# A four-layer conditioned feed-forward chain: warp planes by tap, router on x, one more half tile per expert block, a shorter norm

## The edit

- Hats, products and columns of the warp (H, M, C) are laid out in planes by tap: each tap's values for all pixels lie together. The product of 3x3 taps, written to nine neighbours before, goes to nine planes; the sums of rows and columns read planes. The two reductions over columns of a pair of images become two adds of planes.
- The router's product is taken of x (four small products beside the attention's) and its result is then weighted by the attention, two products with four columns. The transposed attended rows (four products and a copy) are dropped.
- The last three tiles of each block's list are half tiles, where two were. When a list has more full tiles than fit before them, the plan covers the last full tile with two half tiles.
- The adapter's norm: (x - mean) * gamma and then * rstd + beta, four operations that need rstd only in the second pair.
- The `ORDER` strings of all engines are other strings (not shown).

```diff
--- before.py
+++ after.py
@@ -55,6 +55,7 @@
 VIRT = 2 * EXP
+HALVES = EXP - 1
@@ -71,7 +72,8 @@
 C_STEP, C_SCALE = C_LOW8 + VIRT * VIRT, C_LOW8 + VIRT * VIRT + VIRT
-C_TILE, C_BASE = C_SCALE + 3, C_SCALE + 3 + max(NTILE)
+C_TILE, C_LATE = C_SCALE + 3, C_SCALE + 3 + max(NTILE)
+C_BASE = C_LATE + max(NTILE)
 CCONST = C_BASE + NBK * (EXP + 1)
@@ -106,88 +108,88 @@
 ORDER = {
...
 }
@@ -217,7 +219,7 @@
-    return P if TFIRST[TBLOCK[n] + 1] - n <= 2 else TILE
+    return P if TFIRST[TBLOCK[n] + 1] - n <= HALVES else TILE
@@ -561,7 +563,7 @@
         ET = XTA[:, TT * P:2 * TT * P]
-        C1T = sb("c1_T", TT * D)
+        XR = sb("x_router", TT * EXP)
         C1 = sb("c1", TT * D)
@@ -827,24 +831,24 @@
                         win = ap(V, shift[k] + a * IWIN, [[WLEN, NG], [WY, TAP], [1, TAP]])
-                        hy = ap(H, HY + (a * PX + k) * NG * TAP, [[TAP, NG], [0, TAP], [1, TAP]])
-                        out3 = ap(M, k * NG * TAP * TAP, [[TAP * TAP, NG], [TAP, TAP], [1, TAP]])
+                        hy = ap(H, HY + (a * PX + k) * NG, [[1, NG], [0, TAP], [QPX, TAP]])
+                        out3 = ap(M, k * NG, [[1, NG], [IPX, TAP], [IPX * TAP, TAP]])
                         ins = v.tensor_tensor(out3, win, hy, ALU.mult)
                     yield from ch.spaced(ins)
-                    col = C[:, (a % 2) * IPX * TAP:(a % 2 + 1) * IPX * TAP]
-                    row = lambda k: ap(M, k, [[TAP, IPX * TAP]])
+                    col = ap(C, (a % 2) * IPX, [[2 * IPX, TAP], [1, IPX]])
+                    row = lambda k: ap(M, k * IPX * TAP, [[IPX, TAP], [1, IPX]])
                     yield from ch.spaced(v.tensor_tensor(col, row(0), row(1), ALU.add))
...
                     if a % 2:
-                        both = C[:, :]
-                        hx = ap(H, (a - 1) * IPX * TAP, [[1, 2 * IPX * TAP]])
+                        both = ap(C, 0, [[2 * IPX, TAP], [1, 2 * IPX]])
+                        hx = ap(H, (a - 1) * IPX, [[QPX, TAP], [1, 2 * IPX]])
                         yield from ch.spaced(v.tensor_tensor(both, both, hx, ALU.mult))
+                        yield from ch.spaced(v.tensor_tensor(C[:, 0:2 * IPX], C[:, 0:2 * IPX], C[:, 2 * IPX:4 * IPX], ALU.add))
                         if a == 1:
                             after(dve, E["c0"], 16 * QI * GJ * q)
-                        for b in (0, 1):
-                            o = ap(W, (a - 1 + b) * IPX, [[NG * GI, GJ], [1, GI], [GI, NG]])
-                            v.tensor_reduce(o, ap(C, b * IPX * TAP, [[GI * NG * TAP, GJ], [NG * TAP, GI], [TAP, NG], [1, TAP]]),
-                                            AX.X, ALU.add).then_inc(E["part"], 1)
+                        o = ap(W, (a - 1) * IPX, [[NG * GI, 2 * GJ], [1, GI], [GI, NG]])
+                        term = lambda off: ap(C, off, [[GI * NG, 2 * GJ], [NG, GI], [1, NG]])
+                        v.tensor_tensor(o, term(0), term(4 * IPX), ALU.add).then_inc(E["part"], 2)
@@ -1004,13 +1008,20 @@
                 zd = ap(pl, PL_Z + VIRT * TILES, [[VIRT, TILES], [1, VIRT]])
-                ins = v.tensor_tensor(zt, ap(cst, C_TILE, [[1, TILES], [0, VIRT]]), ap(pl, PL_IN, [[0, TILES], [1, VIRT]]), ALU.is_ge)
+                split = col(PL_S, 1)
+                yield from ch.spaced(v.tensor_scalar(split, col(PL_IN + EXP - 1, 1), float(TILES - HALVES), None, ALU.is_gt))
+                late = cst[:, C_LATE + max(NTILE) - TILES:C_LATE + max(NTILE)]
+                yield from ch.spaced(v.scalar_tensor_tensor(col(PL_L, TILES), late, split, cst[:, C_TILE:C_TILE + TILES],
+                                                            ALU.mult, ALU.add))
+                ins = v.tensor_tensor(zt, ap(pl, PL_L, [[1, TILES], [0, VIRT]]), ap(pl, PL_IN, [[0, TILES], [1, VIRT]]), ALU.is_ge)
                 yield from ch.spaced(ins)
...
                 yield from ch.spaced(v.tensor_tensor(zt, zt, ap(cst, C_STEP, [[0, TILES], [1, VIRT]]), ALU.mult))
-                v.scalar_tensor_tensor(col(PL_R, TILES), cst[:, C_TILE:C_TILE + TILES], float(TILE), col(PL_R, TILES),
-                                       ALU.mult, ALU.add)
+                ins = v.scalar_tensor_tensor(col(PL_R, TILES), col(PL_L, TILES), float(TILE), col(PL_R, TILES), ALU.mult, ALU.add)
+                yield from ch.spaced(ins)
+                second = col(PL_R + TILES - HALVES + 1, 1)
+                v.scalar_tensor_tensor(second, split, float(P), second, ALU.mult, ALU.add)
                 yield from ch.spaced(v.tensor_reduce(col(PL_E, TILES), zt, AX.X, ALU.add))
@@ -1071,17 +1082,19 @@
                 yield
+                dve.wait_ge(E["b_yv"], q + 1)
+                dve.wait_ge(E["gb2"], 16 * QI * (q + 1))
+                for u in range(TT):
+                    cu = CB[:, u * D:(u + 1) * D]
+                    ins = v.scalar_tensor_tensor(cu, cu, mv[:, 2 * u:2 * u + 1], GB2[:, 2 * u * D:(2 * u + 1) * D],
+                                                 ALU.subtract, ALU.mult)
+                yield from ch.spaced(ins)
                 dve.wait_ge(E["b_pow"], q + 1)
-                dve.wait_ge(E["b_yv"], q + 1)
-                for u in range(TT):
-                    ins = v.tensor_scalar(CB[:, u * D:(u + 1) * D], CB[:, u * D:(u + 1) * D], mv[:, 2 * u:2 * u + 1],
-                                          mv[:, 2 * TT + u:2 * TT + u + 1], ALU.subtract, ALU.mult)
-                yield from ch.spaced(ins)
-                dve.wait_ge(E["gb2"], 16 * QI * (q + 1))
-                gam = ap(GB2, 0, [[2 * D, TT], [1, D]])
-                bet = ap(GB2, D, [[2 * D, TT], [1, D]])
-                yield from ch.spaced(v.tensor_tensor(tile3(CB[:, :]), tile3(CB[:, :]), gam, ALU.mult))
-                v.tensor_tensor(tile3(CB[:, :]), tile3(CB[:, :]), bet, ALU.add).then_inc(E["b_ln"], 1)
+                for u in range(TT):
+                    cu = CB[:, u * D:(u + 1) * D]
+                    ins = v.scalar_tensor_tensor(cu, cu, mv[:, 2 * TT + u:2 * TT + u + 1],
+                                                 GB2[:, (2 * u + 1) * D:(2 * u + 2) * D], ALU.mult, ALU.add)
+                ins.then_inc(E["b_ln"], 1)
@@ -1238,7 +1251,7 @@
                     after(act, E["part"], QI * (q - 1) + 2 * half + 2)
-                    tap = lambda k: ap(H, k + half * QPX // 2 * TAP, [[QPX * TAP, 2], [TAP, QPX // 2]])
+                    tap = lambda k: ap(H, k * QPX + half * QPX // 2, [[QPX * TAP, 2], [1, QPX // 2]])
                     th = ap(T, half * QPX // 2, [[QPX, 2], [1, QPX // 2]])
@@ -1279,6 +1292,7 @@
                 s.activation(AT[0:ADIM, 0:QT], A1[0:ADIM, 0:QT], ACT.Tanh, bias=attb[0:ADIM, :]).then_inc(E["a_tanh"], 1)
+                s.copy(XR[:, :], A1[:, QT:QT + TT * EXP]).then_inc(E["a_xr"], 1)
                 yield
@@ -1289,10 +1303,9 @@
                 yield
-                act.wait_ge(E["a_cp"], q + 1)
-                s.copy(C1T[:, :], A1[:, :]).then_inc(E["a_cT"], 1)
-                for u in range(TT):
-                    yield
+                for u in range(TT):
+                    if u:
+                        yield
                     act.wait_ge(E["a_rows"], TT * q + u + 1)
@@ -1460,9 +1473,14 @@
                                      start=(d == 0), stop=(d == NDB - 1))
+                for u in range(TT):
+                    for d in range(NDB):
+                        last = te.matmul(A1[:, QT + u * EXP:QT + (u + 1) * EXP], XTA[:, d * QT + u * P:d * QT + (u + 1) * P],
+                                         router[:, d * EXP:(d + 1) * EXP], start=(d == 0), stop=(d == NDB - 1))
                 last.then_inc(E["a_att"], 1)
...
                 pe.wait_ge(E["a_tanh"], q + 1)
+                pe.wait_ge(E["a_xr"], q + 1)
                 te.matmul(A1[:, 0:QT], attv[0:ADIM, :], AT[0:ADIM, 0:QT], start=True, stop=True).then_inc(E["a_score"], 1)
@@ -1471,17 +1489,9 @@
                 pe.wait_ge(E["a_eT"], q + 1)
-                for d in range(NDB):
-                    for u in range(TT):
-                        last = te.matmul(A1[:, d * QT + u * P:d * QT + (u + 1) * P], X[:, u * D + d * P:u * D + (d + 1) * P],
-                                         ET[:, u * P:(u + 1) * P], start=True, stop=True)
-                last.then_inc(E["a_cp"], 1)
-                yield
-                pe.wait_ge(E["a_cT"], q + 1)
-                for u in range(TT):
-                    for d in range(NDB):
-                        last = te.matmul(A1[:, u * EXP:(u + 1) * EXP], C1T[:, d * QT + u * P:d * QT + (u + 1) * P],
-                                         router[:, d * EXP:(d + 1) * EXP], start=(d == 0), stop=(d == NDB - 1))
+                for u in range(TT):
+                    last = te.matmul(A1[:, u * EXP:(u + 1) * EXP], ET[:, u * P:(u + 1) * P], XR[:, u * EXP:(u + 1) * EXP],
+                                     start=True, stop=True)
                 last.then_inc(E["a_lg"], 1)
@@ -1672,6 +1682,7 @@
     cc[:, C_TILE:C_TILE + max(NTILE)] = np.arange(max(NTILE))
```

(71 more changed lines are left out.)

86 lines of the change are left out of this document (17 added, 69 removed).

## What the kernel has to compute

```python
def warp(X, dx, angle):                # bilinear warp of each of 128 images, 64 x 256, by rotation and shift
    ...
    return gather(iy0, ix0)*(wy0*wx0) + gather(iy0, ix1)*(wy0*wx1) + gather(iy1, ix0)*(wy1*wx0) + gather(iy1, ix1)*(wy1*wx1)

def attend(hidden, W1, b1, v, prompt_type_ids):
    scores = tanh(hidden @ W1 + b1) @ v
    p = softmax(where(mask, scores[:, None, :], -1e30))
    return (p @ hidden) / cnt[..., None]

def experts(x, w1, b1, w2, b2, wr, br):   # E=4 experts, the best K=2 of each row; D=256, H=1024
    logits = x @ wr + br
    topk_vals, topk_idx = top_k(logits, 2)
    gates = softmax(topk_vals)
    ...
    return sum over the two chosen of gates * (gelu(x @ w1[e] + b1[e]) @ w2[e] + b2[e] + offset[e])

def adapter(h, ids, W1, b1, W2, b2, gamma, beta):
    x = h + relu(h @ W1[ids] + b1[ids]) @ W2[ids] + b2[ids]
    return (x - mean(x)) * rsqrt(var(x) + 1e-5) * gamma[ids] + beta[ids]

x = x + bitlinear_ffn(warp(x))            # rows quantised to 8 bits, weights to -1, 0, 1
x = x + experts(attend(x))
x = x + sparse_freq_mix(adapter(x))
x = x + gated_bitlinear_ffn(x @ W[category] + b[category])
```

## Where the time went without the edit

| what | value |
|---|---|
| time, median of 3 (lowest, highest) | 2786.11 us (2775.46, 2790.3) |
| the profiled execution: own time, span | 2795.15 us, 2793.2 us |
| busy: PE, DVE, ACT, POOL | 2206.7, 1942.3, 1700.3, 978.7 us |
| chain that ended last, by engine | PE 29%, DVE 29%, issue 14%, DVEq 6%, DMA 6%, SPq 5%, ACT 5% |
| adapter norm, L1077, L1083, L1084 (DVE busy) | 36.5, 22.1, 22.1 us |
| L1052, scalar_tensor_tensor on 128x256, mean | 480 ns |
| w_hat on ACT, written three apart (L1243), and w_t, contiguous (L1246), both 128x512, mean | 903 ns, 617 ns |

### Its profile

One profiled execution on the slowest core, in us unless ns is written; L12 is line 12 of the kernel. 1 busy time (PEld: TensorE's weight loads), 2 busy tenths in 40 slices (PEclk: granted clock), 3 DMA queues, 4 the chain that ended last, 5 costly groups with the idle time before them and its releaser, 6 DMA issues.

```text
span 2793.2 us, 51201 instructions
## 1 busy us (share of the span) xinstructions
PE 2206.7 (79%) x12308; PEld 1691.9 (61%) x12308; DVE 1942.3 (70%) x7924; ACT 1700.3 (61%) x2791; POOL 978.7 (35%) x1092
## 2 busy tenths in 40 slices
PE   4003498885988588888998888889888889999975
PEld 2002277663776466666676666667666668788753
DVE  3447666688877677777787888878887776543444
ACT  0013355565777467675767777777767766776652
POOL 0123333434333443344344454344444440310110
PEclk9555599996999799999999999999999999999987
DMA  4542334335344345444444454545445445545431
GB/s 150 218 143 64 102 110 124 119 105 153 96 142 118 115 146 150 131 133 139 133 147 128 138 147 137 165 139 161 136 142 152 140 137 152 169 155 168 147 114 55
DMA packets 293876, 378.58 MB, mean 136 GB/s; under 512 B 127138, under 2 KB 236615, under 8 KB 278604
## 3 DMA queue, kind: packets, MB, share of 16 engines
q1 hardware_dynamic: 262576, 299.64, 35.5%
q0 software_dynamic: 28672, 68.21, 8.7%
q10 hardware_dynamic: 2332, 7.47, 0.7%
HBM read 292.53 MB, written 74.24 MB: 131 GB/s over the span
## 4 chain that ended last, share of the span: by engine, by line
PE 29%; DVE 29%; issue 14%; DVEq 6%; DMA 6%; SPq 5%; ACT 5%; POOL 1%; another core or an unknown queue 1%; ACTq 0%; POOLq 0%
DVE w_prod L832 8%; PE bank L1537 8%; PE bank L1521 8%; DVEq L823 5%; DMA w_win<-in_windows,w_idx 3%; PE bank L1415 3%; PE bank L1421 2%; SPq L678 2%; DVE front_tile_stats L884 2%; DVE hidden_front L880 1%; PE bank L1403 1%; DVE w_cols L836 1%; DVE w_cols L837 1%; PE bank L1409 1%; PE bank L1591 1%
## 5 line engine op out<-in xcount | busy, mean ns | idle before, releaser
L1159 POOL DMA_INDIRECT w_win<-in_windows,w_idx x512 | 518.7, 1013 | 703.3 <-DMA w_win<-in_windows,w_idx 499.6
L832 DVE TENSOR_TENSOR w_prod<-w_win,w_hat 128x36 f32<-128x36 f32 x4096 | 522.4, 196 | 287.7 <-issue 279.6
L1537 PE MATMUL bank<-moe_w,moe_hidden_T 128*128 x2688 | 678.3, 394 | 22.5 <-DVE moe_y L1032 18.1
L1521 PE MATMUL bank<-moe_xT,moe_w_tile 128*128 128x256 f32 (+1 forms) x3008 | 676.3, 369 | 8.5 <-ACT moe_xT L1318 8.4
L1521 PEld LDWEIGHTS bank<-moe_xT,moe_w_tile 128*128 128x128 f32 x3008 | 537.9, 197 | 89.9 <-ACT moe_xT L1318 12.6
L1537 PEld LDWEIGHTS bank<-moe_w,moe_hidden_T 128*128 128x128 f32 x2688 | 503.0, 196 | 112.2 <-issue 46.9
L1335 ACT ACTIVATE moe_hidden_T<-bank,moe_b 128x256 f32<-128x256 f32 (+1 forms) x752 | 295.4, 446 | 200.8 <-PE bank L1521 167.0
L1335 ACT ACT_TABLE_LOAD x145 | 186.0, 1283 | 75.4 <-PE bank L1521 64.4
L1179 POOL DMA_INDIRECT moe_in_sorted<-c,rows x128 | 134.8, 1053 | 253.2 <-DVE rows L971 92.0
L1193 POOL DMA_INDIRECT moe_y_back<-moe_out_sorted,rows_back x128 | 125.9, 984 | 260.8 <-DVE rows_back L1042 105.1
L1415 PE MATMUL bank<-L_w_ternary,q1T_front 128*128 128x512 fp8e4 x256 | 88.3, 431 | 103.0 <-DVE hidden_front L880 89.4
(11 more groups left out here) (257 smaller groups left out, 4033.1 us busy)
## 6 DMA issues: line engine op xcount, KB each, us to landing
moe_w_tile<-in_moe_w SPq DMA_DIRECT2D x94, 1024.0 KB
L_cond_W<-in_L_cond_W SPq DMA_DIRECT2D x128, 256.0 KB
adapters<-in_adapter SPq DMA_DIRECT2D x128, 192.5 KB
moe_x<-moe_in_sorted SPq DMA_DIRECT2D x74, 256.0 KB
moe_out_sorted<-moe_y SPq DMA_DIRECT2D x74, 256.0 KB
gamma_beta<-in_gamma_beta SPq DMA_DIRECT2D x128, 128.0 KB
w_win<-in_windows,w_idx POOLq DMA_INDIRECT x512
moe_in_sorted<-moe_w_tile SPq DMA_DIRECT2D x8, 1024.0 KB, 12.5
```

What stands on the lines that cost most here:

```text
L832: ins = v.tensor_tensor(out3, win, hy, ALU.mult)
L1159: gp.indirect_dma_start(out=V[:, g_ * WLEN:(g_ + 1) * WLEN], out_offset=None, in_=t["windows"], in_offset=bass.IndirectOffsetOnAxis(ap=idx ...
L1521: last = te.matmul((H0, H1)[r % 2][:, (f % FPU) * TILE:(f % FPU) * TILE + width(n)], W1[n % 3][:, d * F + f * P:d * F + (f + 1) * P], XT[: ...
L1537: last = te.matmul(Y[:, u * D:(u + 1) * D], hT[:, (f % (2 * FPU)) * TILE + u * P:(f % (2 * FPU)) * TILE + (u + 1) * P], ap(moe2, weight + ...
```

## Forecast, written ahead of the run

The prediction took VectorE as the tighter bound in the middle and TensorE as setting the end after 2200 us. VectorE's 45 us and 30 us from shorter chains gave 2786 - 75 = 2711; it predicted 2710 us, range 2630 to 2790.

## On the chip

The edit saved 3.8% of the run time.

The changed kernel takes 2681.5 us (median of 9; 2671.8 to 2687.52) where the kernel before took 2788.79 (median of 10 beside it): a ratio of 0.9615, 95% interval 0.9596 to 0.9634, or 107 us less. The profiled execution took 2684.31 us.

The account below looks back on a forecast made before the run.

Parts of the forecast that it names:

- shorter expert and router chains: Expert and router chains, which set the last 600 us: shortening them gives 30 us more; lists should also start earlier.
- the norm: Adapter's norm on VectorE: its four passes, at 480 ns for each 256 columns, give about 20 us.
- VectorE is the tighter of the two in the middle: From 1700 to 2200 us: VectorE busy 402 of 500 us, TensorE 438, but VectorE also loses idle time before warp products.
- The 280 us of idle time ahead of the warp's products: Ahead of the warp products: VectorE loses 280 us of idle time ending with "issue", making it tighter than TensorE.
- TensorE's work: Expert tiles and router: ten more half tiles save about 75 us, 80 with transposes; the router change saves 20 net.
- VectorE's operations: Warp and norm on VectorE: 20 us of gain, or 68 if spaced writes cost nothing; 45, the mean, is counted.
- Row sums: Warp sums on VectorE, 384 elements read as neighbours instead of three apart: 256 sums at 130 ns less, 33 us.
- the two adds of columns: Warp on VectorE: two adds in place of two reductions give some 15 us more.
- The products' spaced writes: Warp on VectorE: 4096 products write 36 elements far apart, costing 12 ns each, 50 us in all.
- the case that would make the kernel slower: Spaced writes cost 30 ns or more each, 120 us of VectorE against 68 saved; near 2830 us; chance slower 0.13.
- ScalarE's hats: Warp hats on ScalarE, no longer written three apart: about 50 us less, off the path.

## Review

### Why the time came out as predicted, and for which reason it did

The forecast was 2710 us within 2630 to 2790, faster, and the time is 2681.5. The direction and the range held; the sum behind them named the wrong main cause. It added 45 us from cheaper VectorE operations and 30 us from shorter expert and router chains, and left the other issue order out. The operations on VectorE that it counted gave little or no time and the order decided what the others gave, so that the total came within 30 us is largely luck.

**The main cause.** The gain comes from the new issue order together with operations that fit it. All changed operations in the old order gave 0.5% (ratio 0.9947 to the kernel before, 2787.5 us); the new order with all the old operations lost 0.5% (1.0050, 2813.0 us); together they give 3.85% (0.9615, 2681.5 us). Step by step in the new order, as ratios to the kernel before:

| in the new order | ratio (95%) | step |
|---|---|---|
| all old operations | 1.0050 (1.0025 to 1.0074) | |
| and the router on x | 0.9838 (0.9808 to 0.9869) | -2.1% |
| and the norm in four operations | 0.9690 (0.9647 to 0.9734) | -1.5% |
| and the third half tile | 0.9593 (0.9551 to 0.9634) | -1.0% |
| and the warp in planes (the changed kernel) | 0.9615 (0.9596 to 0.9634) | none measurable |

In the old order the same router is worth nothing (0.9997). With the warp in planes the third half tile is worth 0.6% (0.9679 with two half tiles).

**How the order acts.** Each profile splits into VectorE's busy time and the rest, in which it waits. The last column is the sum of the busy times of VectorE's groups (one for each line and tile of the kernel) less its own busy time, which is what instructions of different groups overlap:

| kernel | span us | VectorE busy | not busy | overlap |
|---|---|---|---|---|
| before | 2793.2 | 1942.3 | 851 | 138 |
| router on x, old order | 2795.3 | 1944.9 | 850 | 138 |
| all changed operations, old order | 2787.4 | 1908.1 | 879 | 145 |
| old operations, new order | 2810.7 | 1844.1 | 967 | 232 |
| and the router on x, new order | 2726.7 | 1846.6 | 880 | 234 |
| the changed kernel | 2682.4 | 1802.1 | 880 | 253 |
| the changed kernel, VectorE's steps grouped by thread within each eight | 2998.5 | 1912.7 | 1086 | 151 |
| all changed operations, old order, VectorE's steps dealt out over the threads within each sixteen | 3344.2 | 1824.1 | 1520 | 218 |

The overlap goes with the order and hardly with the operations: 138 to 145 us in the old order, 232 to 253 in the new, 151 where the new one's steps were grouped again, 218 where the old one's were dealt out. So the order takes some 100 us off VectorE's busy time (98 with the old operations, 106 with the changed ones). It does so by putting steps of other threads between a step and the one that waits for it: instructions that start 0.02 to 0.05 us after the end of the one in front number 1,621 with the changed operations in the old order and 522 in the new; most others start some 0.08 to 0.09 us before that end. It pays only if each step finds its operands there. With the old router and norm VectorE waited 86 us for the router's product and 60 for the norm's power, and the 98 us won were gone. With the router on x the first of these waits fell to 2 us, and the time by 2.1%. The norm's first pair no longer needs the power; the wait for it fell from 61 to 32 us in the kernel that has the norm and the router of the change. These 29 us can be part of the norm's 1.5%, some 41 us; how much of it they make isn't shown.

**The steps of the forecast.**

- "VectorE is the tighter of the two in the middle", so less work there gives time: not borne out in this form. The profiles fit it: from 200 to 2000 us VectorE's busy time is the same before and after (1382 and 1392 us), with 12% more instructions in it, and the warp ends 296 us earlier. But the new order with the old operations took 98 us off VectorE and ended its warp 202 us earlier, and the kernel was 0.5% slower. Laying the warp out by pixel again made VectorE 32 us busier, and no time was lost. The time went with how long the engines wait in place.
- The 280 us of idle time ahead of the warp's products, which the forecast took as VectorE's loss, were no room for this change: 321 us stand there after it. Ahead of these products VectorE's sequencer loads the offsets of the windows, 128 loads of mostly 2.1 us, which the change leaves as they were. VectorE was idle for 218 us during them before and for 239 after.
- TensorE's work: about 75 us of busy time from half tiles and 20 from the router were forecast; 55 and 16 came. The count of expert products is the forecast's, but each one left took up to 5 ns longer (398 ns for 393 and 394 in the larger shapes), some 20 us in all; the cause of that stays open. In the old order, all operations together cut TensorE by 63 us and its idle time rose by 58. Cutting the engine that waits gave next to nothing until the order let the work through; in the new order the third half tile gave 18 to 30 us (30 with the warp by pixel, 2715.3 against 2685.1). The forecast's 30 us for shorter chains were too few: in the new order the router's chain alone gave 2.1%, some 59 us.
- VectorE's operations: 45 us of time were counted from durations, and this is the term that failed. Row sums gave 31 us of busy time, where 33 were forecast, but the two adds of columns gave nothing (65.9 for 64.7 us, 15 forecast), the norm 3 us (77.4 for 80.7, 20 forecast), and the products cost 13. The norm's typical operation takes the forecast's 480 ns (479 and 476 in its two pairs). But 22 of the 128 take 1.37 to 1.58 us, 21 us more in all: they run beside an add that GpSimd issues right behind the power, and end 0.28 to 0.29 us after it. Laying the warp out by pixel again cost no time at all (0.9593 against 0.9615). What the forecast left out is the order: it took each instruction's duration as its cost, where the wait between two dependent ones is a cost as well.
- The products' spaced writes: 12 ns each were forecast, and 30 for the case that would make the kernel slower; the mean rose by 25 ns (196 to 221). Their busy time rose by 13 us only, where 4096 x 25 ns would be 102: the longer instructions lie under each other. The Trainium skill ("Vector Engine (DVE) Microarchitecture Reference", Measured stream behaviour on trn2) has 1.71 ns against 1.05 per column for a destination that hops 4 KiB at every element. By its figures, 36 elements cost an estimated 24 ns more; the trace's 25 ns is near that. But the same edit has the y hats read far apart as well, so no run shows what the writes cost alone.
- ScalarE's hats fell from 903 to 633 ns, about 50 us, off the path, as forecast.

**What stays open.** The order's letters for the longer router chain and the old norm were set here by a rule, mostly two letters on. An order made for the old operations and woven as well as this one might place them better; none was tried. The old order's letters were adapted to the changed operations in the same way. So it is shown that this order needs the shorter router chain, not that no order could gain without it. Whether the weaving on VectorE or the larger plan of the order on all engines counts for more isn't settled either: moving VectorE's steps by a few places, to take the weaving out or to put it in, cost some 310 and 550 us, mostly in waits, in one case with 84 us less to do.

### What to carry to other kernels

Where engines issue in a fixed order and wait in place, an operation is worth what the order can make of it: test a change of operations and a change of order each alone, and both together, before a gain is put down to either. On an engine with many short dependent steps, compare the sum of its groups' busy times with its own; the difference is the overlap of different groups, and putting a step of another thread between two dependent steps raises it, provided that its operands are ready. Shorten first the chain across engines whose product such an engine is found waiting for.

### What the runs showed of the hardware

A VectorE instruction that waits for the one just ahead starts 0.03 to 0.04 us after its end; an independent one starts 0.08 to 0.09 us before it. Over the kernel's 7,954 VectorE instructions the order moved the overlap of different groups from 145 to 253 us with the same operations. A product that writes 36 elements to 36 places far apart, and reads its hats far apart, took 221 ns where one that writes 36 neighbours took 196. A load of window offsets by VectorE's sequencer took 2.1 us; during its 128 loads, 289 us in all before the change, VectorE was idle for 218 us.

Where the norm's operation on VectorE met GpSimd's add of 128x512 (1.25 to 1.27 us by itself) at its start, it lasted until the add was through: the operation of 128x256 took 1.37 to 1.58 us instead of 0.48 in 22 of 128 cases and ended 0.28 to 0.29 us after the add. In the 6 cases where the add started 0.08 to 0.41 us after the operation, that took its usual 0.47 to 0.48 us. The old norm's first operation took 1.32 to 1.37 us instead of 0.41 in 13 of 64 cases, and ended 0.15 to 0.16 us after it. In the new order it met the add in 29 of 64 cases, and its mean rose from 611 to 841 ns. Such a duration is no cost of the operation itself: the add starts right behind the power that the operation waits for.
